# Values projected for two tiles of tokens per bank instead of one, in an attention and mixture-of-experts block

### Which function is being tuned?

```python
# x is (4, 1024, 256), 16 heads of 16
qkv = (x @ w_qkv).reshape(Bc, Lc, 3, H, HD)
q, k, v = (qkv[:, :, 0], qkv[:, :, 1], qkv[:, :, 2])
q = rope(jnp.transpose(q, (0, 2, 1, 3)), Lc)
k = rope(jnp.transpose(k, (0, 2, 1, 3)), Lc)
v = jnp.transpose(v, (0, 2, 1, 3))
att = softmax(jnp.einsum('bhqd,bhkd->bhqk', q, k) * scale)
out = jnp.einsum('bhqk,bhkd->bhqd', att, v)     # then projection, layernorm,
                                                # 16 experts (2 per token), layernorm
```

### What was edited?

One step now projects two neighbouring tiles of 128 tokens into the two halves of one bank (four matmuls in the program instead of two), and ScalarE copies both halves in one instruction of 128x512. Steps 7 and 11 of a unit carry it instead of steps 7, 10, 11 and 12. In the lead, four steps carry two tiles each instead of eight steps with one each.

```diff
-V_AT = [7, 10, 11, 12]
+V_AT = [7, 11]
...
         if s in V_AT and u % GROUPS >= 2 and u // GROUPS + 1 < B:
-            found.append(("v", u // GROUPS + 1, u % GROUPS % 2 * 4 + V_AT.index(s)))
+            found.append(("v", u // GROUPS + 1, u % GROUPS % 2 * 2 + V_AT.index(s)))
...
-        if 1 <= k <= KT:
+        if 1 <= k <= KT // 2:
             found.append(("v", 0, k - 1))
...
             def project_v(b, tile):
                 out = bank(at["v", b, tile])
-                for k in range(2):
-                    last = nc.tensor.matmul(out[:, 0:D], xt_sb[:, k, tile * P:(tile + 1) * P],
-                                            w_sb[:, k, :, 2 * HG * HD:3 * HG * HD], start=(k == 0), stop=(k == 1))
+                for n in range(2):
+                    for k in range(2):
+                        last = nc.tensor.matmul(out[:, n * D:(n + 1) * D], xt_sb[:, k, (2 * tile + n) * P:(2 * tile + n + 1) * P],
+                                                w_sb[:, k, :, 2 * HG * HD:3 * HG * HD], start=(k == 0), stop=(k == 1))
                 last.then_inc(bank_filled, 1)
...
-                nc.scalar.copy(v_sb[b % 2][:, tile, :, 0:HD],
-                               scores_ps[at["v", b, tile] % RING][:, 0:D].rearrange("p (h d) -> p h d", d=HD)).then_inc(bank_freed, 1)
+                nc.scalar.copy(v_sb[b % 2][:, 2 * tile:2 * tile + 2, :, 0:HD],
+                               scores_ps[at["v", b, tile] % RING][:, :].rearrange("p (n h d) -> p n h d", n=2, d=HD)).then_inc(bank_freed, 1)
```

### Where does the old version spend its time?

One profiled execution on the slowest core, in us unless ns is written; L12 is line 12 of the kernel. 1 busy time (PEld: TensorE's weight loads), 2 busy tenths in 40 slices (PEclk: granted clock), 3 DMA queues, 4 the chain that ended last, 5 costly groups with the idle time before them and its releaser, 6 DMA issues. The chain is left out here.

```text
span 1271.0 us, 23030 instructions
## 1 busy us (share of the span) xinstructions
PE 1060.6 (83%) x7954; PEld 535.5 (42%) x7955; DVE 882.1 (69%) x1294; ACT 715.0 (56%) x1435; POOL 479.6 (38%) x598
## 2 busy tenths in 40 slices
PE   1999999999999999999999999979445759999300
PEld 0433334433334433334343333359334547777200
DVE  3679888789888789888889899237462325445187
ACT  0158777778777778777778788823011213333113
POOL 5523343343343433442433520012026645555353
PEclk7779999999999999999999999989667879999755
DMA  5123232132332231331331340025588855444397
GB/s 144 41 35 76 77 69 62 49 59 63 90 60 57 62 60 51 102 60 43 77 59 36 82 96 2 2 79 164 156 252 238 268 158 165 141 137 159 106 353 246
DMA packets 95771, 134.57 MB, mean 106 GB/s; under 512 B 12736, under 2 KB 77632, under 8 KB 95680
## 3 DMA queue, kind: packets, MB, share of 16 engines
q1 hardware_dynamic: 76096, 87.11, 25.4%
q0 software_dynamic: 15360, 42.04, 11.9%
q10 hardware_dynamic: 4224, 4.19, 1.0%
HBM read 57.73 MB, written 42.02 MB: 78 GB/s over the span
## 5 line engine op out<-in xcount | busy, mean ns | idle before, releaser
L454 DVE TENSOR_REDUCE negmax<-maxima_ps 128x1 f32<-128x1024 f32 x512 | 624.9, 1224 | 120.9 <-PE maxima_ps L290 117.5
L405 ACT ACTIVATE probs<-scores_ps 128x512 f32<-128x512 f32 x1024 | 557.4, 597 | 100.4 <-PE scores_ps L275 58.8
L290 PE MATMUL maxima_ps<-k_st,q_st 48*128 48x512 f32 x1024 | 373.3, 452 | 22.9 <-DMA k_st<-part 18.3
L275 PE MATMUL scores_ps<-q_st,k_st 50*128 50x512 f32 x1024 | 377.1, 448 | 0.1
L308 PE MATMUL acc_ps<-probs,v_sb 128*32 128x256 f32 x4096 | 328.7, 393 | 9.0 <-ACT acc_sb L412 8.6
L275 PEld LDWEIGHTS scores_ps<-q_st,k_st 50*128 50x128 f32 x1024 | 156.4, 186 | 202.7 <-ACT probs L405 158.8
L523 POOL DMA_DIRECT2D q_st<-part x192 | 96.4, 511 | 237.4 <-PE scores_ps L275 224.4
L290 PEld LDWEIGHTS maxima_ps<-k_st,q_st 48*128 48x128 f32 x1024 | 153.2, 188 | 34.7 <-issue 22.3
L308 PEld LDWEIGHTS acc_ps<-probs,v_sb 128*32 128x32 f32 x4096 | 81.7, 108 | 196.0 <-issue 115.8
L1104 PE MATMUL gate_up_ps<-weights,rows_t 128*128 x448 | 123.9, 401 | 4.1 <-issue 2.5
L1057 POOL DMA_INDIRECT out_dram<-result,result_row x80 | 77.4, 967 | 70.1 <-ACT result L1150 36.4
(11 more groups left out here) (118 smaller groups left out, 843.8 us busy)
## 6 DMA issues: line engine op xcount, KB each, us to landing
q_st<-part POOLq DMA_DIRECT2D x192, 64.0 KB, 4.5
rows_dram<-blank POOLq DMA_DIRECT2D x16, 642.5 KB, 3.7
rows<-rows_dram SPq DMA_DIRECT2D x20, 514.0 KB, 3.8
k_st<-part SPq DMA_DIRECT2D x64, 128.0 KB, 5.1
to_scatter<-rows_dram SPq DMA_DIRECT2D x16, 512.0 KB, 6.0
routed<-out_dram SPq DMA_DIRECT2D x16, 512.0 KB, 8.9
swapped<-raw SPq DMA_DIRECT2D x60, 128.0 KB, 2.0
xt_sb<-in_x_t SPq DMA_DIRECT2D x4, 1024.0 KB, 5.1
```

What stands on the lines that cost most here:

```text
L275: nc.tensor.matmul(out[:, :], k_st[w % 2][base:base + ROWS + M_ROWS, n % 2, s % KT * P:(s % KT + 1) * P].bitcast(F32R), q_st[w % 2][base:b ...
L290: mm = nc.tensor.matmul(maxima_ps[n % GROUP_RING][:, kh * HALF:(kh + 1) * HALF], q_st[w % 2][base:base + ROWS, qt // 4, j % 2, qt % 4 * P: ...
L405: nc.scalar.activation(probs[t % PROBS][:, n, :], scores_ps[at["score", t, n] % RING][:, :], ACT.Exp, scale=SCALE).then_inc(bank_freed, 1)
L454: nc.vector.tensor_reduce(negmax[m // KT][:, group_head(m, i), m // 2 % 4:m // 2 % 4 + 1], maxima_ps[n % GROUP_RING][:, :], AX.X, ALU.max, ...
```

### How fast was the old version?

| | |
|---|---|
| time, median of 3 | 1273.82 us |
| the profiled execution's own time | 1272.79 us |
| its span in the trace | 1271.0 us |
| TensorE (PE) busy | 1060.6 us, 83% |
| VectorE (DVE) busy | 882.1 us, 69% |
| ScalarE (ACT) busy | 715.0 us, 56% |
| GpSimd (POOL) busy | 479.6 us, 38% |
| mean granted TensorE clock | 0.911 |

### Faster or slower?

About level: a run takes 0.2% less time than it did.

The change takes the kernel from 1273.52 to 1271.24 us, medians of 22 runs each. The ratio is 0.998, with a 95% interval of 0.9972 to 0.9988, which is 1.5 to 3.6 us saved. The profiled execution has a span of 1269.7 us, 1.3 under the one of before.

The account below looks back on a forecast made before the run. The prediction took TensorE's stream to bound attention where the change acts. From 1273.8 us it took 2.4 for twelve steady-part pairs and 0.6 for the lead, giving 1270.8 us, range 1267.8 to 1274.2.

Parts of the forecast that it names:

- The bound: Attention where the change acts: TensorE's stream bounds it, so each values step lengthens the kernel by what it takes of TensorE.
- The size of a visit: Steady part: one doubled values step takes about 1.92 us against 2.12 for two, 0.20 saved per pair, 2.4 us altogether.
- ScalarE hides beside it: At a values step under scoring: the copy on ScalarE hides beside TensorE's work; no size given.
- The lead: Batch 0's values: four doubled steps fit mostly unseen beside VectorE, four later steps lose values work at half clock; 0.6 us saved.
- The other side: Emptied lead steps idle TensorE; half clock comes later, covers some 8 us more scoring, costs 4 us net: 1274.8 us.

### Why was the prediction right, and which term of its sum was not?

The main cause of the gain is that TensorE goes to the values projection 12 times instead of 24 while it makes scores, and each visit costs it about 0.20 us beyond the columns it multiplies. In the trace the next score starts 1.06 us behind a visit with one tile, 1.92 behind one with two and 3.65 behind one with four, which is 0.86 us a tile and 0.20 a visit. With two tiles a visit under scoring alone, and the lead before the first score left as it was, the kernel measured 0.9975 of before (0.9963 to 0.9988). Twelve visits fewer make 2.4 us; the whole change made the kernel 2.28 us faster in the median (ratio 0.998, interval 0.9972 to 0.9988). The forecast's sum was 3.0 us, of which 2.4 are these visits and 0.6 the lead. The 2.28 us are 0.18%, just short of the 0.2% at which the forecast drew its line between faster and the same; the interval reaches to both sides of it.

**The bound.** The forecast said that TensorE's stream sets the length of attention under scoring, so that whatever a visit takes goes straight into the time. That held: from first score to first score step 7 of a unit takes 2.46 us without a visit, 3.52 with one of one tile, 4.38 with one of two and 6.11 with one of four, so each visit's whole length (1.06, 1.92, 3.65) reaches the step. The part of attention at full clock went from 741.75 to 739.12 us, 2.63 less. Twelve times 0.20 explains 2.4 of it; the other 0.2 is about as much as that stretch differs between kernels with the same steady part (738.99 to 739.37).

**The size of a visit.** The forecast read it off a neighbour in the same trace, the projection of queries and keys, which multiplies as many columns as a doubled values step would (two matmuls of 512 against four of 256) and took 1.92 us to the next score. The doubled step took 1.92 as well. This was no luck: the projection of queries and keys has the same fixed part (its four matmul records start 0.43 us apart, which makes 1.72 of the 1.92), and it was the fixed part that the forecast took for the thing saved.

**ScalarE hides beside it.** The forecast gave ScalarE's copies no part in the sum, although they shrank from 11.9 to 9.4 us. With a pair of tiles projected in one visit but into two banks, with two copies as before, the next score still started after 1.92 us, and the part of attention at full clock took 739.23 us. So neither the copies nor the turns of the bank ring make the gain.

**The lead, mis-sized.** The forecast put 0.6 us on the lead, holding that four doubled steps fit beside VectorE mostly unseen and that four later steps get lighter at half clock. From the second to the eleventh pair of VectorE's reductions the lead took 29.11 us before and 29.09 after: nothing saved. Three more traces with the doubled lead show 29.09 and 29.10, one more with the lead of one tile per step 28.48, so what the doubling did to the lead lies between nothing and 0.6 us lost. The emptied late steps did get lighter: from the sixth to the tenth pair it took 12.69 us after the change, against 12.94 and 13.85 in the two traces with one tile per step, the longer of which had the clock at half sooner. Three of the four doubled steps were hidden as well, but the first stands behind the projection of queries and keys in the same lead step, and there VectorE's distance from pair to pair grew from 3.45 to 4.30 us, which takes the saving back. With the doubled steps moved one step later it fell to 2.95, and the lead to 27.45. With the lead alone doubled the kernel measured 0.9998 of before (0.9988 to 1.0008). The work of a step was looked at by its mean in a stretch of the lead, not at the one step that already had another projection in it.

**The other side.** The forecast feared a half clock that comes later and covers more of scoring. The clock fell 5 us later, but it was back at full only some 1.3 us later, an estimate from the granted clock of 0.88 and 0.75 between 80 and 85 us, while the first score came 0.48 us later (67.31 and 67.79 us). So it covered about 0.8 us more of scoring and not some 8. The second projection of queries and keys under scoring, where the clock is at full, came 0.92 us later than before. Part of that is scatter between executions: with the lead of one tile per step it lies at 87.17 and 87.30 us in two traces, with the lead of two at 87.47, 87.52, 87.78 and 88.09. With the doubled steps one lead step later it came at 84.45 us, so the lead has more to give than the change took from it, as far as one trace can show that.

**What stays open.** Why a visit costs 0.20 us was not taken apart. The Trainium skill, "TensorEngine Tiling (Array Packing)", section "Tiling Modes", says that a change of the array's tiling drains TensorE. The kernel's scores use 50 rows at one of two bands, its product with the values 32 columns, its projections the whole array, so a visit adds such a change; the trace's 0.20 us per visit, whatever the number of tiles, is in line with it. One place in the trace of before has a values tile without that change on the way in: in the lead it stands directly behind the projection of queries and keys, which uses the whole array too.

```profile
39.64 1.03 PE L326 MATMUL scores_ps<-w_sb,xt_sb 128*128 128x256 f32 x4
40.60 0.73 PE L290 MATMUL maxima_ps<-k_st,q_st 48*128 48x512 f32 x4
```

The next matmul starts 0.96 us behind it instead of 1.06, and 1.82 instead of 1.92 behind the two tiles that stand there after the change. So about half of the 0.20 goes when the visit joins another projection. Whether the tiling itself or the load of new weights costs it is not shown, since no run kept the one and changed the other.

### What carries over to other kernels?

When TensorE bounds a stage and small side work is spread through it, count the visits, not only the columns: fit a fixed part from two visits of different length in the trace, and gather side work into fewer visits; here two tiles a visit paid, and four paid again in one trace. Before work is doubled up in a stretch that another engine bounds, look at each step that receives it, since one that already holds other work can show it in full, as here 0.85 of a tile's 0.86 us. Where whole runs scatter by more than the effect, as here, cut the trace at two events that both kernels have.

### What did the runs show of the hardware?

The clock does not rise at the same moment in each execution. From the first pair of VectorE's reductions to the second, where all kernels here run the same instructions, it took 4.15 us before the change, 4.71 after it and 3.96 with the doubled lead one step later; the granted clock between 35 and 40 us was 0.82 in the first and 0.69 in the second. The parts behind attention, which no kernel here touched, took 439.15 to 442.68 us in the seven traces, a spread larger than the whole effect.
